# Head attention rows straight from spread values, and a last pair transposed on TensorE, in an attention and FP4 feed-forward kernel

## The diff under test

In the opening GpSimd adds the output bias to the first four tiles and copies their values, spread over the partitions, into `v_head`; a product of `v_head` with `wp` lands the attention of these tiles in PSUM in their own layout, so that `pick` and its product are gone. Eight filler matmuls ahead of `cT @ Wout` are removed and those ahead of the first gate product go from 28 to 20. ScalarE keeps the values ahead of its weight split and loads the SiLU table ahead of the weight evacuations, and the top-k reads PSUM directly. In the drain ScalarE splits pair 30 ahead of the last SiLU, the last tiles' products are made tile by tile, TensorE transposes the last pair through PSUM in pieces that ScalarE and VectorE copy out, and VectorE adds the residual for that pair instead of a matmul with a scaled identity. For the six tiles before it that matmul comes first instead of last.

```diff
--- before.py
+++ after.py
...
 N_PIECES = 4
+CUT = FF // P
+PARTS = ((0, CUT), (CUT, DCH), (CUT, CUT + 3), (CUT + 3, DCH))
+TURNS = ((0, 0), (0, 1), (1, 0), (1, 2), (1, 3))
+TURN_BANK = (0, 1, 3, 4, 5)
 
 
...
 
             def turn_h(i):
-                if i // 2 == NP - 1:
-                    sp.wait_ge(s["z_done"], i % 2 + 1)
+                if i // 2 == NP - 2:
+                    sp.wait_ge(s["z_lo"], 2 + i % 2)
                 else:
-                    if i // 2 >= NP - 3:
-                        sp.wait_ge(s["z_lo"], i // 2 - NP + 4)
+                    if i // 2 == NP - 3:
+                        sp.wait_ge(s["z_lo"], 1)
                     else:
                         sp.wait_ge(s["loh"], i + 1)
...
-            pool.wait_ge(s["w_split"], 3 * N_GU)
-            pool.memset(pick[:, :, :], 0.0).then_inc(s["pick_set"], 1)
-            pool.wait_ge(s["pick_set"], 1)
-            pool.affine_select(out=pick.rearrange("p j (h r) -> p j h r", r=ROWS8), in_=pick.rearrange("p j (h r) -> p j h r", r=ROWS8),
-                               compare_op=ALU.not_equal, fill=1.0, base=0, pattern=[[-ROWS8, 4], [0, HEADS], [-1, ROWS8]],
-                               channel_multiplier=1).then_inc(s["pick_set"], 1)
+            pool.wait_ge(s["late_loaded"], 32)
+            pool.wait_ge(s["trx"], 2)
+            pool.tensor_tensor(xs[:, 0:4, :], xs[:, 0:4, :], bout_bc[:, 0:D].unsqueeze(1).broadcast_to([P, 4, D]), ALU.add)
+            pool.wait_ge(s["trc"], 2 * NQ)
+            pool.wait_ge(s["v_ev"], 2)
+            for two in range(2):
+                last = pool.tensor_copy(
+                    v_head[:, two].rearrange("p t (h r) -> p t h r", r=ROWS8),
+                    v_all[:, 0:4 * DH].rearrange("p (t r two) -> p t r two", t=4, two=2)[:, :, :, two].unsqueeze(2).broadcast_to(
+                        [P, 4, HEADS, ROWS8]))
+            last.then_inc(s["spread_v"], 1)
+            pool.wait_ge(s["m_sums"], 2)
+            pool.tensor_tensor(neg_mean[:, 0:4], neg_mean[:, 0:4], bout_bc[:, D:DA].broadcast_to([P, 4]), ALU.add
+                               ).then_inc(s["head_sum"], 1)
             w_lo(N_GU)
             w_lo(N_GU + 1)
...
+            for g in range(2):
+                keep_v(g)
             w_split(N_GU)
             w_split(N_GU + 1)
-            for g in range(2):
-                keep_v(g)
             act.wait_ge(s["t_steps"], 3)
-            act.activation(wexp[:, :], corr[:, 0, 0:P], ACT.Exp, bias=nmx[:, 0:1]).then_inc(s["t_exp"], 1)
-            evacuate_weights(act, range(GU_FILLS))
+            act.activation(wexp[:, :], bank(4)[:, 0:P], ACT.Exp, bias=nmx[:, 0:1], scale=1.0 / (B * DH)).then_inc(s["t_exp"], 1)
+            act.preload_act_table(ACT.Silu)
+            evacuate_weights(act, range(EARLY))
             w_hi(N_GU)
+            evacuate_weights(act, range(EARLY, EARLY + 1))
             w_hi(N_GU + 1)
-            act.preload_act_table(ACT.Silu)
+            evacuate_weights(act, range(EARLY + 1, GU_FILLS))
 
             def silu(i):
...
                 act.activation(c.bitcast(BF16), c.bitcast(BF16), ACT.Square, bias=root[:, 0:1]).then_inc(s["z_split"], 1)
 
+            def keep_turned(k):
+                act.wait_ge(s["z_turn"], k + 1)
+                act.wait_ge(s["d_done"], 2 * NP - 5 + TURNS[k][0])
+                src, dst = turned(k)
...
                     normalise_x(st + 3)
                     residuals(2 * st - 7)
+                    if st == NP - 1:
+                        residual(2 * NP - 8)
+                        split_h(j)
                     silu(2 * st + 1)
-                    split_h(j)
+                    if st < NP - 1:
+                        split_h(j)
                     split_x(n)
                     if st == 1:
-                        evacuate_weights(act, range(GU_FILLS + 4, len(FILLS)))
+                        evacuate_weights(act, range(GU_FILLS + 3, GU_FILLS + 4))
                 elif st == NP:
-                    residual(2 * st - 8)
-                    residual(2 * st - 7)
                     last_split(0)
-                    residual(2 * st - 6)
-                    residual(2 * st - 5)
+                    residual(2 * NP - 7)
+                    residual(2 * NP - 6)
+                    residual(2 * NP - 5)
                     last_split(1)
-                elif st > NP + 1:
-                    residuals(2 * st - 8)
-                    residuals(2 * st - 7)
+                    keep_turned(0)
+                    keep_turned(1)
+                    residual(2 * NP - 4)
+                    keep_turned(2)
+                    keep_turned(4)
+                    residual(2 * NP - 3)
 
 
         @block.tensor
...
                 kind, part, a, b = FILLS[f]
-                need(pe, s["w_ev"], f - 3 if f < GU_FILLS else f - 1)
-                dst = bank16(f % 4 if f < GU_FILLS else 6 + f % 2)
+                if f < GU_FILLS:
+                    need(pe, s["w_ev"], f - EARLY if f >= EARLY else 0)
+                    if f == EARLY:
+                        pe.wait_ge(s["v_ev"], 1)
+                else:
+                    need(pe, s["w_ev"], f - 1)
+                dst = bank16(GU_BANK[f] if f < GU_FILLS else 6 + f % 2)
...
             pe.wait_ge(s["late_loaded"], 32)
             pe.wait_ge(s["m_sums"], 2)
             for h in range(2):
                 pe.matmul(bank(5 + 2 * h)[:, 0:DA], cT[:, :], wout_sb[:, h, :], start=True, stop=True).then_inc(s["t_pe"], 1)
 
-            pe.wait_ge(s["w_ev"], GU_FILLS)
             v_rows = v_all[:, :].rearrange("p (n two) -> p n two", two=2)
-            for g in range(4):
+
+            def attend_head(j):
                 for h in range(2):
-                    if g == 0:
-                        pe.wait_ge(s["t_steps"], 10 + h)
+                    if j == 0:
+                        pe.wait_ge(s["t_steps"], 9 + h)
+                    last = pe.matmul(bank(HEAD_BANK[j])[:, 0:DA], v_head[:, h, j, :], wp[:, h, :], start=(h == 0), stop=(h == 1))
+                last.then_inc(s["direct"], 1)
+
+            def attend(g):
+                pe.wait_ge(s["w_ev"], EARLY + g + 1)
+                for h in range(2):
                     last = pe.matmul(bank(A_BANK[g])[:, 0:DA], v_rows[:, P * g:P * (g + 1), h], wp[:, h, :],
                                      start=(h == 0), stop=(h == 1))
                 last.then_inc(s["t_pe"], 1)
-                if g == 1:
-                    pe.wait_ge(s["t_steps"], 12)
-                    pe.wait_ge(s["pick_set"], 2)
-                    for j in range(4):
-                        pe.matmul(bank(PICK_BANK[j])[:, 0:DA], pick[:, j, :], a_sb[:, 0, :], start=True, stop=True).then_inc(s["picked"], 1)
+
+            pe.wait_ge(s["spread_v"], 1)
+            pe.wait_ge(s["w_ev"], EARLY)
+            attend_head(0)
+            attend_head(1)
+            attend(0)
+            attend_head(2)
+            attend_head(3)
+            for g in range(1, 4):
+                attend(g)
 
             def gu_bank(i, k):
...
             def down(j):
-                dst = bank(6 + j % 2)[:, 0:D]
...
+                    if j % 2 == 0:
+                        turn_last(0)
+                else:
+                    out_ready(pe, j - 2)
+                if late:
+                    pe.matmul(dst, ident_out[:, :], xs[:, j, :], start=True, stop=False)
+                if not final:
+                    pe.wait_ge(hT[j % 4], 16 * (j // 4 + 1))
                 for c in range(DCH):
-                    last = pe.matmul(dst, hqT[:, j % 4, c, :], dT_hi[:, c, :], start=(c == 0), stop=(added(j) and c == DCH - 1))
+                    if final and j % 2 == 0 and c in (0, CUT):
+                        if c:
+                            turn_last(1)
+                        pe.wait_ge(s["z_ev"], 2 if c else 1)
+                    if final and j % 2 == 1 and c in (0, CUT, CUT + 3):
+                        if c == CUT:
+                            pe.wait_ge(s["z_ev_v"], 1)
+                        else:
+                            pe.wait_ge(s["z_ev"], 4 if c else 3)
+                    last = pe.matmul(dst, hqT[:, j % 4, c, :], dT_hi[:, c, :], start=(c == 0 and not late),
+                                     stop=(c == DCH - 1 and (final or late or added(j))))
                     if c < LOCH:
                         pe.matmul(dst, hqT[:, j % 4, c, :], dT_lo[:, c, :], start=False, stop=False)
-                if not added(j):
+                if not final and not late and not added(j):
                     last = pe.matmul(dst, ident_out[:, :], xs[:, j, :], start=False, stop=True)
                 last.then_inc(s["d_done"], 1)
...
+                    if TURNS[k][0] == t:
+                        dst = turned(k)[0]
+                        c0, c1 = PARTS[TURNS[k][1]]
+                        pe.wait_ge(s["z_done"], 2 * t + (1 if c0 == 0 else 2))
+                        for c in range(c0, c1):
```

(173 more changed lines are left out.)

19 lines of the change are left out of this document (10 added, 9 removed).

## The computation

```python
def attention(Q, K, V, Wq, bq, Wout, bout):          # Q = layernorm(x), K = V = ctx
    q, k_, v = [(A @ Wq + bq).transpose(0, 2, 1) for A in (Q, K, V)]     # head size 16
    corr = jnp.real(jnp.fft.ifft(fft(q) * jnp.conj(fft(k_)))).mean(axis=(0, 1))
    W_topk, I_topk = jax.lax.top_k(corr, 12)
    W_topk = jax.nn.softmax(W_topk)
    R3 = sum(w * jnp.roll(v, -shift, axis=-1) for w, shift in zip(W_topk, I_topk))
    R = jnp.broadcast_to(R3[:, None], (B, 16, 16, L)).reshape(B, L, 256)
    return R @ Wout + bout

def fp4_quant_dequant(x):                            # blocks of 16 along the last dim
    scale = jnp.maximum(jnp.max(jnp.abs(xb), axis=-1, keepdims=True) / 6.0, 1e-12)
    idx = jnp.searchsorted(_MID, jnp.abs(xb / scale))
    return (_GRID[idx] * jnp.sign(xb) * scale).reshape(shape)

x = x + attention(layernorm(x), ctx, ctx, Wq, bq, Wout, bout)
x = x + ffn(layernorm(x))     # w_gate, w_up: 704 x 256, w_down: 256 x 704, all by fp4_linear
                              # h = silu(gate) * up; out = fp4_linear(h, w_down)
```

## Where the time went without the edit

| | before |
|---|---|
| median of 3 runs | 478.52 us (478.27 to 481.03) |
| profiled execution, its own time | 479.78 us |
| span of the profiled execution | 477.3 us |
| PE busy | 445.2 us (93%) |
| DVE busy | 436.4 us (91%) |
| ACT busy | 384.4 us (81%) |
| POOL busy | 248.5 us (52%) |
| chain that ended last | PE 80%, DVE 9%, ACT 3%, DMA 3%, issue 2% |

### Profiler output for the unedited kernel

How to read it: one execution, slowest core, us unless ns; L and a number is a source line. 1 busy time by engine, 2 the same in 40 slices (tenths; PEclk the granted TensorE clock), 3 DMA queues, 4 the chain that set the end, 5 groups by cost and what they waited for, 6 DMA issues and landing times.

```text
span 477.3 us, 9868 instructions
## 1 busy us (share of the span) xinstructions
PE 445.2 (93%) x3362; PEld 300.8 (63%) x3362; DVE 436.4 (91%) x768; ACT 384.4 (81%) x642; POOL 248.5 (52%) x338
## 2 busy tenths in 40 slices
PE   4599995978699999999999999999999999999987
PEld 4488885844366666666666666666666666666675
DVE  3699987579999999999999999999999999999982
ACT  3369969599988888888888888888888888867572
POOL 4157750544466655665555666666666655433310
PEclk9799997999999999999999999999999999999999
DMA  7999901442256678656567666676666666555565
GB/s 242 339 349 347 345 13 33 90 90 67 59 116 138 139 121 159 128 126 129 129 130 139 140 134 139 132 134 131 139 139 137 140 116 141 107 105 106 119 139 129
DMA packets 164849, 68.66 MB, mean 144 GB/s; under 512 B 129216, under 2 KB 164544, under 8 KB 164800
## 3 DMA queue, kind: packets, MB, share of 16 engines
q1 hardware_dynamic: 164800, 68.03, 62.2%
HBM read 27.38 MB, written 9.18 MB: 77 GB/s over the span
## 4 chain that ended last, share of the span: by engine, by line
PE 80%; DVE 9%; ACT 3%; DMA 3%; issue 2%; SPq 1%; POOL 1%; DVEq 0%; POOLq 0%; ACTq 0%
PE ps L889 16%; PE ps L890 15%; PE ps L891 15%; PE ps L899 15%; PE ps L901 8%; PE ps L903 3%; PE ps L740 2%; PE ps L750 2%; DMA ctx_sb<-in_ctx_dram 2%; PE ps L763 2%; DVE a_bst L994 1%; ACT h_c L565 1%; DMA hqT<-ctx_sb 1%; ACT h_c L562 1%; DVE hb L1145 1%
## 5 line engine op out<-in xcount | busy, mean ns | idle before, releaser
L889 PE MATMUL ps<-guT_hi,a_xT 128*128 128x512 f16 (+1 forms) x384 | 139.5, 363 | 7.9 <-DVE hb L1145 5.4
L890 PE MATMUL ps<-guT_lo,a_xT 128*128 128x512 f16 (+1 forms) x384 | 139.5, 363 | 0.0
L891 PE MATMUL ps<-guT_hi,a_xT 128*128 128x512 f16 (+1 forms) x384 | 139.4, 363 | 0.0
L899 PE MATMUL ps<-dT_hi,hqT 128*128 128x256 f16 x704 | 129.2, 273 | 2.6 <-DMA hqT<-ctx_sb 2.6
L901 PE MATMUL ps<-dT_lo,hqT 128*128 128x256 f16 x384 | 87.3, 273 | 0.0
L492 POOL TENSOR_TENSOR ctx_sb<-w_q_lo,sl 128x704 f16<-128x704 f16 x58 | 87.2, 1524 | 0.0
L621 ACT ACTIVATE w_raw<-ps,inv_gu 128x704 f32<-128x704 f32 x64 | 53.9, 841 | 33.4 <-PE ps L891 33.3
L899 PEld LDWEIGHTS ps<-dT_hi,hqT 128*128 128x128 f16 x704 | 68.9, 98 | 13.7 <-DMA hqT<-ctx_sb 3.7
L508 POOL TENSOR_TENSOR sl<-bm,sh 128x240 f16<-128x240 f32 (+2 forms) x34 | 20.5, 604 | 95.0 <-DVE y_h L1241 72.8
L889 PEld LDWEIGHTS ps<-guT_hi,a_xT 128*128 128x128 f16 x384 | 37.7, 98 | 45.8 <-DMA a_xT<-ctx_sb 8.6
L562 ACT ACTIVATE h_c<-y_h 128x1408 bf16<-128x1408 bf16 (+3 forms) x39 | 47.9, 1227 | 20.1 <-DVE y_h L1241 16.6
(11 more groups left out here) (164 smaller groups left out, 794.9 us busy)
## 6 DMA issues: line engine op xcount, KB each, us to landing
xs<-in_x_dram SPq DMA_DIRECT2D x16, 512.0 KB, 8.4
ctx_sb<-in_ctx_dram SPq DMA_DIRECT2D x16, 512.0 KB, 7.9
out_dram<-a_xT SPq DMA_DIRECT2D x64, 128.0 KB, 2.2
w_raw<-a_scratch SPq DMA_DIRECT2D x60, 128.5 KB, 2.7
hqT<-ctx_sb SPq DMA_TRANSPOSE x64, 3.8
w_raw<-in_L_ffn_w_down_dram SPq DMA_DIRECT2D x1, 704.0 KB, 8.3
w_raw<-in_L_ffn_w_gate_dram SPq DMA_DIRECT2D x1, 640.0 KB, 5.0
w_raw<-in_L_ffn_w_up_dram SPq DMA_DIRECT2D x1, 640.0 KB, 6.3
```

What stands on the lines that cost most here:

```text
L889: pe.matmul(dst, xt[:, c, :], guT[0][:, c, n0:n1], start=(c == 0), stop=False)
L890: pe.matmul(dst, xt[:, c, :], guT[1][:, c, n0:n1], start=False, stop=False)
L891: last = pe.matmul(dst, xt[:, KC + c, :], guT[0][:, c, n0:n1], start=False, stop=(c == KC - 1))
L899: last = pe.matmul(dst, hqT[:, j % 4, c, :], dT_hi[:, c, :], start=(c == 0), stop=(added(j) and c == DCH - 1))
```

## Measured

The edit cost 1.3% of the run time.

The changed kernel takes 484.97 us (median of 4 runs, 484.22 to 487.21) against 478.48 us for the kernel before (median of 4, 478.27 to 481.03): a ratio of 1.0131, 95% interval 1.0083 to 1.0179. It is slower, outside the stated range. The profiled executions have spans of 482.4 and 477.3 us, 5.1 us apart. The kernel before was measured again beside the experiments, at 479.24 us (22 runs) beside four of them and at 480.36 us (15 runs) beside the other two (the same order in the kernel before, and the opening alone), so each experiment is given as a ratio to it; one of these 15 runs took 941.35 us and is left out of the ratios.

The account below looks back on a forecast made before the run. The prediction took TensorE to bound the kernel between the ends and chains of dependent steps to bound opening and drain. From 478.5 us it took 2.0 (opening) and 2.3 (drain), giving 474.2 us, range 471.0 to 478.0.

Parts of the forecast that it names:

- The steady part is bound by TensorE and does not change: Between opening and drain: TensorE sets the time and little of its work changes, so no gain comes from there.
- The split of pair 30 comes earlier, and with it VectorE's last steps: Drain: the earlier split removes VectorE's idle 1.68 us; tile-by-tile products cost back 0.3 us.
- the drain's term: Drain: earlier split and TensorE transposes of the last pair, less tile-by-tile products, together gain 2.3 us.
- TensorE transposes of the last pair in place of the DMA: Drain: eleven transposes and a 0.75 us copy replace a 3.5 us transpose; 1 us taken, as pair 31 queues on TensorE.
- Removing eight filler matmuls brings wp 1.2 us earlier: Opening: the circulant product starts when its load lands, at 81.3 to 81.8 us; gain 1.2 us, less if the clock is low.
- The spread values save 0.8 us: Opening: the a_sb hand-over and pick products give way to both tiles' products back to back; net gain about 0.8 us.
- the opening's 2 us: Opening: 1.2 us from removing fillers and about 0.8 us from dropping the a_sb hand-over, together 2 us.
- The clock, named as the strongest way to a slower time: Opening: with fewer fillers the clock may stay low or fall again, each costing 2 to 4 us; 479.5 us with drain copies queueing.

Follow-up runs that it names:

- with eight fillers: Changed kernel with eight filler matmuls put back ahead of the product of the circulant with Wout: 485.12 us (4 runs), ratio 1.0103 to the kernel before.
- with both sets back: Changed kernel with tile 56's residual after pair 30's split, eight fillers before the circulant product, 28 not 20 before the first gate product: 479.04 us, ratio 0.9987.

## Review

### Why the prediction was wrong

The forecast was a gain of 4.3 us, to 474.2 us; the kernel became 6.5 us slower, at 484.97 us. The main cause is one line of ScalarE's hand-written order in the drain. Ahead of the split of pair 30 the change puts the residual of tile 56 (the copy of that tile's result out of PSUM), which waits for a down product that TensorE makes only after the last two gate products. ScalarE idled for 5.98 us, and the split began at 457.90 us although its input was there near 452.3. With that line alone moved behind the split and SiLU of tile 63, the changed kernel took 479.37 us instead of 484.97 (0.9991 of the kernel before instead of 1.0131), and the stretch from SiLU of tile 62 to the end went from 31.7 to 26.7 us. With the same order alone put into the kernel before, the time rose from 480.36 to 483.22 us and the stretch from 28.5 to 32.1.

Point by point:

- The steady part is bound by TensorE and does not change: right. Both kernels run from SiLU of tile 6 to that of tile 62 in 315.5 to 315.6 us.
- The split of pair 30 comes earlier, and with it VectorE's last steps (1.4 us of the drain's term, as 1.68 less 0.3): this is the step that failed. The diff moves the split ahead of SiLU of tile 63, but the residual in front of it was passed over. Instead of losing its wait of 1.68 us VectorE waited 4.52, and SiLU of tile 63 came 11.1 us behind that of tile 62, where it had come 3.6 behind. The Trainium skill, in "PSUM — Partial Sum Buffer", section "Engine vs sequencer instructions", says that ScalarE's queue is a strict FIFO. The trace agrees: nothing passed the residual during those 5.98 us.
- An earlier split gives 1.4 us and TensorE transposes of the last pair in place of the DMA give 1 us, 2.3 in the drain together: with the residual out of the way the sum is nearly right, 1.8 us (26.7 against 28.5), but by luck, as its terms are not. The part up to the end of pair 30's down products became 2.1 us shorter, as TensorE's wait of 1.95 us for that pair's DMA was gone; the part behind it became 0.3 us longer. The last pair's transposing DMA had taken 3.5 us, but TensorE had waited for it only 0.68 us, and the transposes in its place kept TensorE for 0.78 us a tile and left a wait of 0.46. No run took the two apart; these are readings of one execution each. With the residual where the change puts it, neither showed in the time.
- Removing eight filler matmuls brings wp 1.2 us earlier, 0.3 of it by a shorter search for the largest values: mis-sized. The forecast's own figures, an end of the fillers at 83.11 us against a start at 81.3 to 81.8, with the 0.3, give 1.6 to 2.1 us and not 1.2. From the issue of the circulant's load to wp it was 3.95 us before and 3.59 in the changed kernel, 0.36 less. The product did start 1.49 us sooner after that issue, but at half clock (2.08 us instead of 1.03), and VectorE had first to finish a multiply of the identity, 1.55 us where it took 0.29. The search was up to 0.2 us shorter.
- The spread values save 0.8 us: with an early clock right for the first tiles, and lost afterwards. Then the first addition came 6.30 us after the load's issue instead of 7.47, 0.8 us of it behind wp. But VectorE takes its list in order, and the reduction of the first normalised pair stands behind all four compact row blocks: it began 11.78 us after the issue, against 11.87 before. Of the opening's 2 us, 0.1 were left at best.
- The clock, named as the strongest way to a slower time: it happened, and in the changed kernel's profiled execution it turned nothing gained into a loss. There the clock rose at 86.75 us instead of 82.0, the reduction began 13.81 us after the issue, 2.0 later than with an early clock, and the clock fell again at 100.4 us, ahead of the first gate product; from that product to SiLU of tile 0 it took 4.16 us, against 3.27 before. The changed opening under the old drain took 481.58 us, a ratio of 1.0034 (1.0006 to 1.0063), about 1.6 us, with the slower half of its ten runs at the lower mean clocks. That the clock is the cause there is likely and not shown, as the one of these ten runs that has a trace is among the faster. The estimate for this way, 479.5 us, was too low because its loss in the drain was another one: the last pair's copies queueing behind residuals on ScalarE. They did not; ScalarE idled 2.09 us ahead of the first of them. The stop ahead of the split was not in it.

A loss of 3.2 us in the drain and 1.6 in the opening make 4.8 of the 6.5 us. The rest is not settled. The four runs of the changed kernel scatter over 3.0 us (484.22 to 487.21), and all four had a low mean granted clock, 0.965 to 0.972.

### What to carry to other kernels

When a step is moved up in an engine's own order, look at every instruction that now stands in front of it and at what that waits for on another engine: one short residual, placed a stage too early, cost more than all the intended gains of the drain. Work brought forward at one place helps only as far as the next in-order queue: ask which row of the receiving engine will start earlier and what stands ahead of it. When a DMA is replaced, count what its reader waited for it (0.68 us here) and not how long it took (3.5 us). Filler matmuls are worth comparing with the gaps they fill, over several runs, as a single execution can show either clock, and they cost something too: with both sets back the product behind them started 4.6 us after the load's issue, against 1.8 without them.

### What the runs showed of the hardware that was not expected

The clock's fall did not follow the length of the idle time alone. Ahead of the first gate product TensorE idled 2.85 us in the changed kernel and the clock fell to 0.50, the low level of 1.2 GHz; with the residual moved back it idled 2.98 us and with eight fillers 3.25 us, and it stayed at full speed. The rise varied too: the same opening reached full clock at 86.75 us in one execution and within 81 to 82 us in another. The Trainium skill, in "TensorE: Matmul & The Clock Gate", section "Part 1: The HAM clock gate", says that the moment of the transition varies from run to run for the same kernel. These executions agree: the two moments lie about 5 us apart.

With it the times spread. Of ten runs of the changed kernel with the residual moved back, the five with a mean granted clock of 0.978 or more took 476.78 to 479.09 us, and the five with 0.971 or 0.972 took 479.64 to 481.95. The changed opening with the old drain divided the same way, 479.95 to 480.99 us at 0.979 or more and 482.18 to 485.85 at 0.965 to 0.972, while the kernel before had 0.978 or more in 36 runs. Where in those other runs the clock was low is not shown, as only one run of each kernel has a trace. The five faster runs with the residual moved back have a median of 477.87 us, below the 479.24 of the kernel before; as they are chosen by their clock, that is a hint of what the change could give and no more.
